# Attention with group norm on eight cores: the order of head assembly on SP, and where four weight and turn steps run

### What does this kernel compute?

```python
x = x + attention(_gn(x), w_qkv, w_proj, b_proj)      # x: (8, 384, 32, 32) float32
# _gn: 32 groups, eps 1e-5
qkv = tokens @ w_qkv.T                                # tokens: (B, 1024, 384)
attn = softmax(einsum('bhnd,bhmd->bhnm', q, k) * 48 ** -0.5)
out = einsum('bhnm,bhmd->bhnd', attn, v)
out = out.reshape(B, N, C) @ w_proj.T + b_proj
```

### What does the change do?

- SP: q of heads 5, 6 and 7 and k of head 5 were issued in one block between rows 6 and 7, k of head 6 behind row 7, k of head 7 behind row 8. Now one assembly stands behind each of rows 1 to 7 (k of 2, 3, 4, q of 5, 6, 7, k of 5), k of head 6 behind row 9, and k of head 7 behind row 11.
- V's weights: their square sum is taken by TensorE within the first qk units, their power of two is set ahead of the last `h_low`, and ScalarE rounds them (`w_high(ALL_V)`) ahead of the first copies of qk.
- PROJ's squares: one ScalarE activation of 128x1152 becomes three of 128x384 at s = 6, 8 and 10; the sum over partitions becomes an auxiliary unit "proj" at s = 14.
- The residuals of V's weights and of the second part of K's weights move from VectorE to GpSimd (one `tensor_scalar` and three `tensor_tensor` each), around its memsets for the heads.
- The turn of the first row maximum is no auxiliary unit any more, and its copy moves from VectorE to ScalarE. The V units shift from slots 2, 4, 6, 7, 10, 11 to 4, 6, 8, 10, 12, 18.
- The four "turn" units of the output move from slots 78, 80, 126, 128 to 78, 86, 126, 128, the last into the bank `sm_ps`. The first four score banks each wait for their own last user.

```diff
     AUX = [(BEFORE, "gn", 0), (BEFORE, "gn", 1)] + [(BEFORE, "qk", i) for i in range(QK_BEFORE)]
-    AUX += [(NT, "max_turn", 0)]
-    AUX += [(s, "v", i) for i, s in enumerate((2, 4, 6, 7, 10, 11, 20, 22, 24, 32, 40, 48, 56, 62, 64, 70))]
+    AUX += [(s, "v", i) for i, s in enumerate((4, 6, 8, 10, 12, 18, 20, 22, 24, 32, 40, 48, 56, 62, 64, 70))]
     AUX += [(s, "qk", QK_BEFORE + i) for i, s in enumerate((-2, 0, 14, 16, 30, 38, 46, 54))]
-    TURN_PERIOD = (39, 63)
-    AUX += [(2 * (TURN_PERIOD[t] + part), "turn", 2 * t + part) for t in range(CT - 1) for part in range(2)]
+    AUX += [(FIRST, "proj", 0)]
+    TURN_PERIODS = (39, 43, 63, 64)
+    AUX += [(2 * period, "turn", i) for i, period in enumerate(TURN_PERIODS)]
     AUX.sort()
-    V_LOW_SLOT = 0
+    SQUARE_SLOTS = (6, 8, 10)
     FIRST_PERIOD = -2
...
     FIRST_VALUES = (FIRST + LAG) // 2
-    LAST_OTHER = max(n for n, (slot, kind, i) in enumerate(AUX) if slot < FIRST - 2)
+    LAST_OTHER = max(n for n, (slot, kind, i) in enumerate(AUX) if slot < FIRST)
     BANK_OF = []
...
         elif n <= LAST_OTHER:
-            BANK_OF.append(("score", n % SCORES))
+            BANK_OF.append(("score", SCORES // 2 if n == LAST_OTHER else n % SCORES))
+        elif slot >= STEPS:
+            BANK_OF.append(("sm", 1))
         else:
-            late = slot >= 2 * FIRST_VALUES or (kind, i) == ("qk", 2 * QK_BEFORE - 1)
-            BANK_OF.append(("o", ((slot // 2 - FIRST_VALUES) // 4 + 1) % 2 if slot >= 2 * FIRST_VALUES else int(late)))
+            BANK_OF.append(("o", ((slot // 2 - FIRST_VALUES) // 4 + 1) % 2 if slot >= 2 * FIRST_VALUES else int(slot > FIRST or kind != "qk")))
     def halves_before(n):
...
             rows_sent = 1
-            for rows, queries, keys in ((2, (), 2), (3, (), 3), (4, (), 4), (7, (5, 6, 7), 5), (8, (), 6), (9, (), 7)):
+            for rows, assemble, u in ((2, assemble_k, 2), (3, assemble_k, 3), (4, assemble_k, 4), (5, assemble_q, 5), (6, assemble_q, 6),
+                                      (7, assemble_q, 7), (8, assemble_k, 5), (10, assemble_k, 6), (12, assemble_k, 7)):
                 for n in range(rows_sent, rows):
...
                 rows_sent = rows
-                for u in queries:
-                    assemble_q(u)
-                assemble_k(keys)
+                assemble(u)
             for n in range(rows_sent, HALVES):
...
                 return mm
+            def wait_low(n):
+                if n in LOWS_BY_POOL:
+                    pe.wait_ge(wlo_pool, CT * (LOWS_BY_POOL.index(n) + 1))
+                else:
+                    pe.wait_ge(wlo_ready, LOWS_BY_DVE.index(n) + 1)
             def first_terms(first_unit, piece, w, h, first, last):
...
                     first_terms(first_unit, piece, HI, HI, True, False)
-                    pe.wait_ge(wlo_ready, piece + 1)
+                    if piece == FIRST_K:
+                        w_all_sum(V)
+                    wait_low(piece)
                     first_terms(first_unit, piece, LO, HI, False, False)
...
                     pe.wait_ge(o_free, halves_before(n))
+                if BANK_OF[n][0] == "sm":
+                    pe.wait_ge(sm_free, STEPS // 2)
                 bank = aux_bank(n)
...
-                    keep_warm(WARM_TURN)
-                    pe.wait_ge(max_ready, 1)
-                    for q in range(QT):
-                        mm = nc.tensor.matmul(bank[0:FIRST_SHIFT + 1, q * P:(q + 1) * P], first_neg[:, q, :], ident[:], start=True, stop=True)
+                elif kind == "proj":
+                    pe.wait_ge(wsum_done, PROJ + CT)
+                    for t in range(CT):
+                        mm = nc.tensor.matmul(bank[:, 0:1], ones[:], w_sum[:, PROJ + t:PROJ + t + 1], start=(t == 0), stop=(t == CT - 1))
                 else:
...
                                  start=True, stop=True).then_inc(sm_full, 1)
+            def first_row_turn():
+                keep_warm(WARM_TURN)
+                pe.wait_ge(max_ready, 1)
+                for q in range(QT):
+                    mm = nc.tensor.matmul(first_row[:, q * P:(q + 1) * P], first_neg[:, q, :], ident[:], start=True, stop=True)
+                mm.then_inc(first_turned, 1)
             def row_turn(n):
...
                     pe.wait_ge(asm_done[0], 16 * HEAD_DMAS[0])
-                    pe.wait_ge(aux_free, AUX_NUMBER["max_turn", 0] + 1)
+                    pe.wait_ge(first_row_ready, 1)
                 elif mt == 0:
                     pe.wait_ge(row_done, 16 * (g // NT))
-                if g == 0:
-                    pe.wait_ge(aux_free, LAST_OTHER + 1)
+                if g < SCORES:
+                    pe.wait_ge(aux_free, max(n + 1 for n in range(LAST_OTHER + 1) if BANK_OF[n] == ("score", g)))
                 if g >= SCORES:
...
             first_qk_units()
-            w_all_sum(V)
             for s in range(FIRST_PERIOD, FIRST + STEPS, 2):
                 g = s - FIRST
-                if s == 0:
-                    w_all_sum(PROJ)
                 if g >= 0:
...
                         max_chunk(s + half)
+                if s == NT:
+                    first_row_turn()
                 for kind, i in AUX_IN_PERIOD.get(s, []):
...
                 nc.scalar.activation(unused_yet.bitcast(BF16), st, ACT.Square, accum_out=w_sum[:, i:i + 1]).then_inc(wsum_done, 1)
+            def proj_square(t):
+                st, _hi, unused_yet = mats[PROJ]
+                act.wait_ge(w_loaded[PROJ], 16)
+                nc.scalar.activation(unused_yet[:, t, :].bitcast(BF16), st[:, t, :], ACT.Square, accum_out=w_sum[:, PROJ + t:PROJ + t + 1])\
+                    .then_inc(wsum_done, 1)
+            def first_row_copy():
+                act.wait_ge(first_turned, 1)
+                nc.scalar.copy(qx[0][FIRST_SHIFT:FIRST_SHIFT + 1, tokens(0)], first_row[FIRST_SHIFT:FIRST_SHIFT + 1, :]).then_inc(first_row_ready, 1)
             def w_high(n):
...
             w_square(V)
+            w_high(ALL_V)
             for kind, i in AUX_IN_PERIOD[BEFORE]:
...
                     aux_high(kind, i)
-                if (kind, i) == ("qk", NH - 1):
-                    w_square(PROJ)
-            w_high(ALL_V)
             for s in range(FIRST_PERIOD, FIRST + STEPS + LAG + DRAIN, 2):
...
                     relu(s // 2)
+                if s in SQUARE_SLOTS:
+                    proj_square(SQUARE_SLOTS.index(s))
+                if s == NT + 2:
+                    first_row_copy()
                 if 0 <= g < STEPS:
...
                 one = slice(i, i + 1)
-                dve.wait_ge(dve_step, steps_done[0])
+                if i == PROJ:
+                    dve.wait_ge(aux_free, AUX_NUMBER["proj", 0] + 1)
+                else:
+                    dve.wait_ge(dve_step, steps_done[0])
                 nc.vector.tensor_scalar(w_down[:, one].bitcast(I32), w_exp[:, one], -1.0, float((2 * F32_BIAS - HALF_BIAS + NORM_LOG2) << 23),
...
             w_low(FIRST_K)
-            for t in range(CT):
+            for t in range(CT - 1):
                 h_low(t)
+            w_power(V)
+            h_low(CT - 1)
             score_factors(pair_power)
             w_low(OTHER_Q)
-            w_low(OTHER_K)
             for kind, i in AUX_IN_PERIOD[BEFORE]:
...
                     aux_out(kind, i)
-                if (kind, i) == ("qk", 1):
-                    w_power(V)
-            dve.wait_ge(dve_step, w_power(PROJ))
-            nc.vector.tensor_tensor(out_scale[:], w_up[:, V:V + 1], w_up[:, PROJ:PROJ + 1], ALU.mult)
             for s in range(FIRST_PERIOD, FIRST + STEPS + LAG + DRAIN, 2):
                 g = s - FIRST
-                for kind, i in AUX_IN_PERIOD.get(s - 2, []):
-                    if kind == "max_turn":
-                        aux_out(kind, i)
-                if s == V_LOW_SLOT:
-                    w_low(ALL_V)
                 if s == PROJ_SLOTS[-1] + 4:
...
                 for kind, i in AUX_IN_PERIOD.get(s, []):
-                    if kind != "max_turn":
-                        aux_out(kind, i)
+                    aux_out(kind, i)
+                    if kind == "proj":
+                        dve.wait_ge(dve_step, w_power_of(PROJ))
+                        nc.vector.tensor_tensor(out_scale[:], w_up[:, V:V + 1], w_up[:, PROJ:PROJ + 1], ALU.mult)
                 if 0 <= s < STEPS - HS and s % HS == HS - (4 if s < HS else 6):
...
             rows_above(0)
-            pool.wait_ge(wlo_ready, OTHER_K + 1)
-            for u in range(1, HEADS):
+            def w_low(n, heads_above):
+                i, t, o = W_LOWS[n]
+                st, hi, lo = mats[i]
+                pool.wait_ge(whi_ready, n + 1)
+                pool.wait_ge(const_done, rows_ready(heads_above))
+                nc.gpsimd.tensor_scalar(st[:, t, o], st[:, t, o], w_down[:, i:i + 1], 1.0, ALU.mult, ALU.mult).then_inc(const_step, 1)
+                pool.wait_ge(const_step, 4 + LOWS_BY_POOL.index(n))
+                for tile in range(CT):
```

(43 more changed lines are left out.)

### Where does the old version spend its time?

How to read it: one execution, slowest core, us unless ns; L and a number is a source line. 1 busy time by engine, 2 the same in 40 slices (tenths; PEclk the granted TensorE clock), 3 DMA queues, 4 the chain that set the end, 5 groups by cost and what they waited for, 6 DMA issues and landing times. The chain is left out here.

```text
span 202.6 us, 4855 instructions; the slowest of 8 cores (200.2 to 202.6 us)
## 1 busy us (share of the span) xinstructions
PE 179.4 (89%) x1832; PEld 95.4 (47%) x1832; DVE 149.2 (74%) x353; ACT 130.3 (64%) x210; POOL 122.4 (60%) x131
## 2 busy tenths in 40 slices
PE   0069997999999999999999499999999999899993
PEld 0055444553464545554556165553554455445641
DVE  2569988375769697889697258899899898767254
ACT  2059494346767796968788259599799799464210
POOL 7000099002458666947695529789999899699200
PEclk9999998599999999999999669999999999999999
DMA  5991024440012020000033302000000000000025
GB/s 138 264 319 55 2 60 113 115 123 0 19 45 62 0 62 0 7 0 3 0 97 107 94 0 62 0 3 2 3 0 3 0 3 2 3 0 3 0 105 207
DMA packets 6655, 10.55 MB, mean 52 GB/s; under 512 B 1512, under 2 KB 2664, under 8 KB 6632
## 3 DMA queue, kind: packets, MB, share of 16 engines
q1 hardware_dynamic: 6632, 10.25, 17.4%
HBM read 3.93 MB, written 1.57 MB: 27 GB/s over the span
## 5 line engine op out<-in xcount | busy, mean ns | idle before, releaser
L1056 POOL TENSOR_TENSOR p_lo<-p_f 128x512 f16<-128x512 f32 x71 | 88.3, 1254 | 44.5 <-ACT p_f L683 44.2
L683 ACT ACTIVATE p_f<-score_ps 128x1024 f32<-128x1024 f32 x64 | 65.3, 1020 | 5.2 <-PE score_ps L542 5.2
L844 DVE CUSTOM_DVE_ANT_0 pair_max<-sm_ps,excess 128x512 bf16<-128x512 f32 x64 | 44.1, 689 | 16.9 <-ACT excess L706 15.9
L706 ACT ACTIVATE excess<-sm_ps 128x512 f32<-128x512 f32 x64 | 38.3, 598 | 26.3 <-PE sm_ps L512 25.0
L858 DVE TENSOR_TENSOR p_lo<-p_f 128x512 f16<-128x512 f32 x57 | 47.1, 828 | 1.5 <-ACT p_f L683 1.5
L558 PEld LDWEIGHTS o_ps<-v_sb,p_f 128*128 128x128 bf16 x512 | 37.7, 98 | 15.4 <-issue 8.6
L558 PE MATMUL o_ps<-v_sb,p_f 128*128 128x97 f16 x512 | 44.9, 206 | 0.0
L560 PE MATMUL o_ps<-v_sb,p_lo 128*128 128x49 f16 x512 | 43.1, 186 | 0.0
L536 PE MATMUL score_ps<-qx,kx 112*128 112x512 f16 (+1 forms) x128 | 39.0, 386 | 3.2 <-DMA qx<-max_t 2.9
L542 PE MATMUL score_ps<-qk,kx 48*128 48x512 f16 x128 | 39.5, 387 | 0.0
L560 PEld LDWEIGHTS o_ps<-v_sb,p_lo 128*128 128x128 f16 x512 | 37.6, 97 | 0.8
(11 more groups left out here) (138 smaller groups left out, 275.8 us busy)
## 6 DMA issues: line engine op xcount, KB each, us to landing
p_f<-w_qkv_t SPq DMA_DIRECT2D x3, 576.0 KB, 9.3
x_res<-x SPq DMA_DIRECT2D x6, 256.0 KB, 5.5
out<-x_res SPq DMA_DIRECT2D x6, 256.0 KB, 2.1
qk<-qk SPq DMA_DIRECT2D x12, 96.0 KB, 2.2
qx<-qk SPq DMA_DIRECT2D x11, 96.0 KB, 2.2
kx<-qk SPq DMA_DIRECT2D x11, 96.0 KB, 2.2
wp_st<-w_proj_t SPq DMA_DIRECT2D x1, 576.0 KB, 11.6
qx<-qk SPq DMA_DIRECT2D x5, 64.0 KB, 2.0
```

Source lines behind the costliest of these rows:

```text
L683: nc.scalar.activation(p_f[:, r:r + 2, :].rearrange("p r n -> p (r n)"), score_all[:, b * HALF:(b + 2) * HALF], ACT.Exp, scale=SCALE)\
L706: nc.scalar.activation(excess[:, k % 2, :], sm_ps[0][:], ACT.Relu).then_inc(excess_ready, 1)
L844: nc.vector.tensor_tensor_reduce(pair_max[:, k % 2, :], sm_ps[1][:], excess[:, k % 2, :], 1.0, LEAST, ALU.add, ALU.max, max_row[:, n % 2, ...
L1056: nc.gpsimd.tensor_tensor(p_lo[:, r, :], p_f[:, r, :], p_hi[:, r, :], ALU.subtract).then_inc(plo_pool, 1)
```

### How fast was the old version?

| | |
|---|---|
| time before, median of 2 | 205.93 us |
| the profiled execution: its time | 204.45 us |
| span of its slowest core (core 1) | 202.6 us |
| spans of the 8 cores | 200.2 to 202.6 us |
| mean granted TensorE clock, core 1 / the other cores | 0.964 / 0.973 to 0.982 |
| busy: PE, DVE, ACT, POOL | 89%, 74%, 64%, 60% of the span |
| PE busy from 80 to 100 us | 19.9 of 20 us |
| first score matmul on core 1 / core 3 | 44.95 us / 44.05 us |

### What happened to the run time?

Change in run time: -4.2%.

The changed kernel takes 197.64 us (median of 11 runs, 195.33 to 199.69) against 205.93 us before (median of 10 runs, 203.68 to 207.99); the ratio is 0.958, with a 95% interval of 0.9523 to 0.9637. It lies beside the 198.0 us that were forecast. Ratios, intervals and median cores in this document leave out executions in which one die ran over 1% longer than the other at a lower clock, or whose time was over 1.5% above the kernel's fastest.

The account below looks back on a forecast made before the run. TensorE was taken to bound the stretch behind the first scores, through its waits and clock. Gains of 2.9 + 2.8 + 1.0 + 1.5 = 8.2 us, less 0.3, gave 205.9 - 7.9 = 198.0 us, range 195.0 to 201.8.

Parts of the forecast that it names:

- TensorE's longest wait behind the group norm: Row of half 7, ready at 108.2 us but sent at 112.48 behind SP's block of assemblies; the 2.9 us wait goes.
- the half-clock stretch behind the wait: TensorE, 114 to 120 us, mean clock 0.52 over 5.87 us of work; full clock expected, giving back about 2.8 us.
- The rest: Gains besides the row's wait and clock: turns 1.0 us and work ahead of the scores 1.5, less 0.3 for new waits.
- The output turns: The second turn, moved further from the first, loses most of the turns' 1.4 us of waits, say 1.0.
- Ahead of the scores: VectorE drops V's residual, ScalarE the squares between first qk copies, and one V unit leaves until later: 1.5 us counted.
- all new waits: Allowance for new small waits in the changed kernel: 0.3 us taken off the gain.
- The early half clock: Slowest core, 34 to 41 us at 0.53, worth 3.3 us; counted as unchanged since TensorE still pauses there.
- The way to the other side: GpSimd's longer chain delays p's first residuals and clocks drop, eating the gain: 208 us; slower by over 2% given 0.02.

### Why was the prediction right, and where its terms were off?

**The main cause is SP's order.** The prediction said that TensorE's longest wait behind the group norm, for the maximum row of half 7 (the eighth half head), came from a block of issues ahead of it in SP's queue, which gather q and k of later heads (18 issues). It also said that the half-clock stretch behind the wait was a consequence. Both were right. The new order alone, on the kernel before, lowered the median core from 200.9 to 195.4 us: 5.5 us, forecast as 2.9 of waiting and 2.8 of clock. With everything else changed and the old order kept, the row lay ready for 5 us, TensorE idled for 3.64 us and then worked at half clock for 5 us and more, and the kernel took 202.07 us instead of 197.64.

The way to read it is to ask what SP does while a finished row lies in `max_t`. On the slowest core before, SP's track was all but solid with issues of about 0.6 us from 100.35 to 112.4 us, while the DMA engines were a third to a half busy from 102 us on (0.34 to 0.52). The row was sent at 112.48 us, 4.2 us after it was ready, and the matmul that needed it started 1.65 us after that. The Trainium skill, "Perfetto Trace Analysis", section "What 'DMA-bound' means", gives the issuing sequencer as one of the things that can bind a DMA-bound kernel: its track is then solid with DMA slices, and these are descriptor generation and not movement of data. The trace agrees for this stretch: the track is full and the engines are not.

**The clock was rightly priced on its own.** The forecast took 5.87 us of work at a mean clock of 0.52 as a loss of 2.8 us. Over the eight cores before, 3.4 to 6.2 us of work ran at half clock there, a loss of 1.7 to 3.1 us, and 2.7 or more on seven of them. That the pause and not the place costs the clock was shown by a smaller block, 15 issues ahead of the row in the changed kernel: it left waits of 0.7 to 1.3 us, and the clock stayed at 1.00 on all eight cores. The Trainium skill, "TensorE: Matmul & The Clock Gate", section "Terms", prices throttled time at its length times one minus the clock ratio. The trace agrees on core 0: SP's new order alone shortened the stretch from its first score to its end by about 6 us (157.9 to 152.0), and the wait of 3.1 us and half of 5.6 us at half clock make 5.9.

**The rest was right in the sum and off in its terms.** All other edits together gave 2.3 us on the median core, forecast as 2.5 less 0.3. How that is made up is read from waits and starts, since no run took these edits apart.

- The output turns lost all of their 1.4 us of waits and not 1.0, and the forecast looked at the wrong turn. It expected the gain from the second turn's later slot, but that turn had waited only 0.4 us; the other 1.0 us was the last turn's, which now has a bank of its own.
- Ahead of the scores 1.9 us were won on core 0, counted from the first projection matmul, and not 1.5. Of this about 0.8 us is one V unit, which only moved behind the first score. The wait for the first block maxima shrank from 2.4 to 0.9 us with V's residual off VectorE, but a new one of 0.7 us, for ScalarE's clipped product, stood beside it.
- Behind the first score, the wait (3.1), the clock (2.8) and the turns (1.4) make 7.3 us on core 0, and 5.8 were gained. Three things came into this stretch: the V unit (0.8 us), the sum of PROJ's squares (0.7 us of TensorE's time) and a wait of 0.6 us for a bank that a qk unit holds. They make 2.1 us, more than the 1.5 that are missing; the other 0.6 us stay open. The forecast had 0.3 us for all new waits, where these two alone make 1.3.

**The early half clock was rightly left in the sum, but for a reason that the forecast did not test.** It counted the half-clock stretch of the slowest core, 34 to 41 us, as unchanged, because TensorE would still pause before it. After the change the slowest core again ran these 7 us at 0.51, yet it was another core, and five others kept full clock throughout. With 20 spare matmuls in the pause no core fell in 32, and the kernel took 195.56 us. So the 197.64 us hold a price that falls now on some cores and now on others, and counts through the slowest. Single runs spread from 195.33 us, when no core fell, to 199.69 us. That TensorE would still pause was right; that the slowest of eight cores would again be one that fell was likely, not sure, and the forecast gave no odds for it.

**The way to the other side did not come.** The forecast's strongest case for a slower kernel was that GpSimd's longer chain (residuals, memsets, bias) would come late and that the clock would fall on every core and once more behind the row. The chain ended at 44.0 us on the slowest core, ahead of GpSimd's first residual of p at 46.7 us. After the change no core of the profile shows a wait of TensorE for the residuals of weights, nor a fall of the clock between 106 and 122 us.

### What carries over to other kernels?

A queue that is issued in one fixed order is an engine: when a small urgent transfer stands behind a block of bulk ones, compare the time when its data was ready with the time when it was issued, and put the bulk pieces one by one into the gaps in which the queue is free. Price a pause of TensorE twice, by its length and by the clock of the matmuls behind it, and read the second from the windows behind it. When several cores run, a fall of the clock on one of them sets the time, so compare the median core as well as the slowest.

### What did the runs show of the hardware that was not expected?

- The clock did not fall on every core behind the same pause. With TensorE busy for 1.75 of 3 us (31 to 34 us), core 0 kept 1.00 and core 2 of the same execution ran the next 7 us at 0.51. Within dense work, pauses of 0.7 to 1.3 us cost no clock on any of eight cores, and pauses of 2.8 to 3.6 us were followed by half clock on all eight, before the change as well as in the changed kernel with SP's old order.
- An issue on SP took about 0.6 us whether it moved 96 KB or the 1 KB of a row (0.63 us), so the number of issues ahead of a row set its delay: 18 held it for 4.2 us on the slowest core before, 15 for 2.1 us on core 0 of the changed kernel with the smaller block.
